# Causal attention in a two-layer decoder: 32-row score tiles and one batch item a step

## The edit

Each step now handles one batch item: all 16 heads at once. Q is taken in four 32-row tiles of two heads, K in two masked copies ("edges"), so a matmul gives 2 x 100 columns, and the two chunks write two halves of a bank; four banks hold the 1600 score columns. One maximum, one subtraction and one exponential cover them. The probabilities are turned in two groups of eight heads through the same two banks, the parts of all 16 heads go through one bank, and an item's heads, their transpose and its projection share one bank, with the projection three steps after the scores. Rows, rotated rows, Q, K and V of the next pair share another. The mask of the next item is written at the end of the step. In the mixture stage ScalarE applies the first normalisation, and normed rows go straight to their place in `x1`, so that their copy is gone. The loops of both causal stages and of the rotation stage are written out.

```diff
-SCORE_UNITS = LANES * DC
-TILE_ROWS = 2 * ROWS
-BLOCKS = TILE_ROWS // HD
+EDGES = 2
-ROUNDS = HEADS_OF_UNIT // HEADS_OF_ROUND
-PROBS_RING = 2
+ROUNDS = NH // HEADS_OF_ROUND
+HEADS_OF_BANK = DC * EDGES
+BANKS_OF_TURN = 2
+HEADS_OF_TURN = BANKS_OF_TURN * HEADS_OF_BANK
...
-        out_bank, side, other, route_bank = g.psum[:, 4, :], g.psum[:, 5, :], g.psum[:, 6, :], g.psum[:, 7, :]
+        parts_bank, spare_bank, make_bank, out_bank = g.psum[:, 4, :], g.psum[:, 5, :], g.psum[:, 6, :], g.psum[:, 7, :]
...
+        def steps_of(even, odd):
+
+            for k in range(1 - AHEAD, PAIRS + 5):
+                even(k, k * LANES)
+                odd(k, k * LANES + 1)
...
-            def score(of, i):
...
-                for j in range(2):
-                    nc.tensor.matmul(scores(j), g.ident_b[0:S, 0:S], g.causal[:, :], start=True, stop=False)
-                for j in range(2):
-                    last = nc.tensor.matmul(scores(j), t.qT[tile_rows(j), of.buf, c, lane, :], t.kT[tile_rows(j), of.buf, c, :, lane, :], start=False, stop=True)
-                last.then_inc(a[i].scores_ready, 1)
+            def mask(b):
+                if b > 0:
+                    pe.wait_ge(s.shifted, b)
+                for r in range(RG):
+                    nc.tensor.matmul(g.psum[0:S, r, 0:HEADS_OF_BANK * S], g.ident_b[0:S, 0:S], g.causal[:, :], start=True, stop=False)
+
+            def scores(b):
+                p, lane = at(b)
+                pe.wait_ge(s.q, p + 1)
+                pe.wait_ge(s.k, p + 1)
+                for c in range(DC):
+                    for r in range(RG):
+                        last = nc.tensor.matmul(g.psum[0:S, r, c * EDGES * S:(c + 1) * EDGES * S], t.qT[row_tile(r), p % TURNS, c, lane, :],
+                                                t.kT[row_tile(r), p % TURNS, c, :, lane, :], start=False, stop=(c == DC - 1))
+                last.then_inc(s.scores_ready, 1)
...
+            def turn_first(b, routed, put):
+                pe.wait_ge(s.probs, b + 1)
+                if b > 0:
+                    pe.wait_ge(s.parts, b)
...
+                turn_probs(b, 0).then_inc(s.first_ready, 1)
+
+            def turn_last(b):
+                pe.wait_ge(s.first_turned, b + 1)
+                turn_probs(b, 1).then_inc(s.last_ready, 1)
...
+            def turn_heads(b):
+                pe.wait_ge(s.heads, b + 1)
+                if b > 0:
+                    pe.wait_ge(s.added, b)
+                turn(nc, g, out_bank, t.heads[:, b % 2, :], DC).then_inc(s.headsT_ready, 1)
+
+            def project(b):
+                pe.wait_ge(s.headsT, b + 1)
+                if b + 1 < B:
+                    pe.wait_ge(s.heads, b + 2)
                 for c in range(DC):
-                    last = nc.tensor.matmul(other[0:S, 0:D], t.headsT[:, lane, c, :], w.proj[:, c, :], start=(c == 0), stop=(c == DC - 1))
+                    last = nc.tensor.matmul(out_bank[0:S, 0:D], t.headsT[:, c, :], w.proj[:, c, :], start=(c == 0), stop=(c == DC - 1))
...
+            # TensorE's order
+            def even(k, n):
+                if is_lane(n):
+                    scores(n)
+                if is_lane(n - 1):
+                    turn_first(n - 1, max(k - 2, 0) if mixture else 0, max(k - 3, 0) if mixture else 0)
+                if is_lane(n - 2):
+                    turn_parts(n - 2)
+                if is_pair(k + 1):
+                    make_rows(k + 1)
+                if is_lane(n - 1):
+                    turn_last(n - 1)
+                if is_lane(n - 3):
+                    project(n - 3)
+                if is_lane(n - 1):
+                    parts_by_v(n - 1)
+                if is_lane(n - 2):
+                    turn_heads(n - 2)
+                if is_pair(k + 1):
+                    make_rope(k + 1) if mixture else make_q(k + 1)
+                if is_lane(n + 1):
+                    mask(n + 1)
+                if is_pair(k + 1) and mixture:
+                    make_q(k + 1)
...
-            def keep_k(of):
-                act.wait_ge(s.k_ready, of.n)
-                for block_of in range(BLOCKS):
-                    last = nc.scalar.activation(t.kT[:, of.buf, :, block_of, :, :], by_both(other), ACT.Copy, scale=t.own[:, block_of:block_of + 1])
-                last.then_inc(s.k, 1)
+            def keep_k(p, edge):
+                act.wait_ge(s.k_ready, p + 1)
+                own = t.own[:, edge:edge + 1]
...
+                    last = nc.scalar.activation(t.kT[:, p % TURNS, :, edge, :, :], by_both(make_bank), ACT.Copy, scale=own)
+                if edge == EDGES - 1:
+                    last.then_inc(s.k, 1)
...
+            def apply(p):                                   # ScalarE, mixture stage
+                act.wait_ge(z.offset, p + 1)
...
+                for lane in range(LANES):
+                    nc.scalar.activation(t.y[:, p % TURNS, lane, :], g.x[:, p * LANES + lane, :], ACT.Identity, bias=u.offset[:, lane, :], scale=m1.rstd[:, lane, :]).then_inc(s.y, 1)
...
+            # VectorE
+            def peak(b):
+                dve.wait_ge(s.scores_ready, b + 1)
+                nc.vector.reduce_max(t.rowmax[:, b % 2, :].rearrange("s (r h) -> s r h", r=RG), all_scores, AX.X).then_inc(s.rowmax, 1)
+
+            def shift(b):
+                dve.wait_ge(s.rowmax, b + 1)
+                nc.vector.tensor_tensor(t.probs[:, b % 2, :, :].rearrange("s (r h) k -> s r h k", r=RG), all_scores,
...
```

More of the change, by code:

```diff
@@ L186, in causal_phase @@
         chunks = lambda ps: ps[:, 0:DC * S].rearrange("p (c s) -> p c s", s=S)
-        tile_rows = lambda j: slice(TILE_ROWS * j, TILE_ROWS * (j + 1))
-        x1_pairs = g.x1[:, :, :].rearrange("s (p l) d -> s p (l d)", l=LANES) if mixture else None
+        row_tile = lambda r: slice(ROWS * r, ROWS * (r + 1))
+        by_banks = lambda rows, banks: rows.rearrange("s (j h) k -> s j (h k)", j=banks)
+        half_of = lambda half: t.probsT[:, half * HEADS_OF_TURN:(half + 1) * HEADS_OF_TURN, :]
+        x1_row = (lambda b: g.x1[:, b, :]) if mixture else None
         block = ctx.enter_context(nc.Block())
[L191 to L217, removed]
+        is_lane, is_pair = (lambda b: 0 <= b < B), (lambda p: 0 <= p < PAIRS)
+        at = lambda b: (b // LANES, b % LANES)
+        place_of = lambda head: head % HEADS_OF_CHUNK // EDGES * HEADS_OF_BANK + head // HEADS_OF_CHUNK * EDGES + head % EDGES
+        def steps_of(even, odd):
+            for k in range(1 - AHEAD, PAIRS + 5):
+                even(k, k * LANES)
+                odd(k, k * LANES + 1)
         def tile_at(eng, quad, k):
@@ L300, in rope, with roots @@
[L300 to L307, removed]
+            def roots(p):
+                if not mixture:
+                    for lane in range(LANES):
+                        norm_root(nc, pool, g, m1, lane, p * LANES + lane + 1)
+                    return
+                n, both = (p + 1) * LANES, [S, LANES, 1]
+                if p > 0:
+                    pool.wait_ge(s.y, p * LANES)
+                pool.wait_ge(m1.done.meanvar, n)
+                nc.gpsimd.tensor_tensor(m1.vareps[:, :, :], m1.meanvar[:, :, 1:2], g.eps[0:S, :].unsqueeze(1).broadcast_to(both), ALU.add).then_inc(m1.done.vareps, LANES)
+                pool.wait_ge(m1.done.vareps, n)
+                nc.gpsimd.tensor_tensor(m1.rstd[:, :, :], m1.vareps[:, :, :], g.neg_half[0:S, 0:LANES].unsqueeze(2), ALU.pow).then_inc(m1.done.rstd, LANES)
+                pool.wait_ge(m1.done.rstd, n)
+                nc.gpsimd.tensor_tensor(u.centre[:, :, :], m1.meanvar[:, :, 0:1], m1.rstd[:, :, :], ALU.mult).then_inc(z.centre, 1)
+                pool.wait_ge(z.centre, p + 1)
+                nc.gpsimd.tensor_tensor(u.offset[:, :, :], u.centre[:, :, :], u.minus[:, :].unsqueeze(2), ALU.mult).then_inc(z.offset, 1)
@@ L308, in rope @@
+            def rope(p, lane):
+                b = p * LANES + lane
+                pool.wait_ge(s.y, b + 1)
+                if b > 0:
+                    pool.wait_ge(z.rope, b)
+                y = t.y[:, p % TURNS, lane, :]
                 y2 = y.rearrange("s (f two) -> s f two", two=2)
@@ L340, in run @@
-            def run(oldest, older, before, here, after, third):
+            def even(k, n):
+                if mixture:
+                    if is_lane(n - 4):
+                        second_root(n - 4)
+                    if is_pair(k + 1):
+                        add_bias(k + 1, 0)
+                    if is_lane(n - 4):
+                        first_norm(n - 4)
+                    if is_pair(k + 1):
+                        add_bias(k + 1, 1)
+                    if is_pair(k - 5):
+                        scatter(k - 5)
@@ L367, in _ @@
-            if mixture:
-                for lane in range(LANES):
-                    rope(FIRST, lane)
-            runs(pool, run)
+                if is_lane(n - 4):
+                    second_root(n - 4)
+                if is_pair(k + AHEAD):
+                    roots(k + AHEAD)
+                if is_pair(k + 2):
```

(230 more changed lines are left out.)

639 lines of the change are left out of this document (145 added, 494 removed).

## The computation

```python
# first causal stage; B, S, D = 32, 100, 256; 16 heads of 16 columns
y = layernorm(x)
q, k, v = split_heads(y @ w_qkv)
scores = where(causal, q @ k.T / sqrt(16), -inf)
x = x + merge_heads(softmax(scores) @ v) @ w_proj
...
# second causal stage (mixture)
y = layernorm(x)
q, k = rope(y) @ Wq.T + bq, rope(y) @ Wk.T + bk
v = y @ Wv.T + bv
attn_out = merge_heads(softmax(causal scores) @ v) @ out_proj_w.T + out_proj_b
x1 = layernorm(y + attn_out) * ln1_w + ln1_b
gates = softmax(x1 @ gate_w.T + gate_b); top_gates, top_idx = top_k(gates, 2)
x = x + layernorm(x1 + sum(top_gates * expert(x1)[top_idx])) * ln2_w + ln2_b
```

## The kernel as it stood

| what | value |
|---|---|
| three runs | 3547.43, 3552.45, 3552.91 us; median 3552.45 |
| profiled execution | 3555.66 us, its span 3553.8 us |
| granted TensorE clock, mean | 0.971 of full speed |
| first causal stage, 10 to 340 us | TensorE busy 309.78 of 330 us |
| second causal stage and its expert tiles, 820 to 1180 us | TensorE busy 334.89 of 360 us, VectorE 273.36, ScalarE 239.77, GpSimd 244.41 |

### One profiled run, no edit

How to read it: one execution, slowest core, us unless ns; L and a number is a source line. 1 busy time by engine, 2 the same in 40 slices (tenths; PEclk the granted TensorE clock), 3 DMA queues, 4 the chain that set the end, 5 groups by cost and what they waited for, 6 DMA issues and landing times. The chain is left out here.

```text
span 3553.8 us, 70619 instructions
## 1 busy us (share of the span) xinstructions
PE 3335.6 (94%) x25756; PEld 2368.0 (67%) x25757; DVE 1846.0 (52%) x5815; ACT 1660.7 (47%) x3507; POOL 1558.4 (44%) x2142
## 2 busy tenths in 40 slices
PE   8998899998999679999799999999999999999997
PEld 5665566665666554444477777777777688999986
DVE  4665777765888555665444544545454455111123
ACT  4654566665776126777355554555455421111111
POOL 1000444444776335553356666665566555000035
PEclk9999999999999779999899999999999999999998
DMA  8501111200000451000100000000000013999952
GB/s 276 202 0 27 41 41 41 53 17 13 19 20 19 116 156 28 17 19 10 43 8 8 14 8 8 8 14 8 8 8 8 1 32 99 325 324 326 326 194 77
DMA packets 111454, 262.80 MB, mean 74 GB/s; under 512 B 24003, under 2 KB 70240, under 8 KB 95840
## 3 DMA queue, kind: packets, MB, share of 16 engines
q1 hardware_dynamic: 90208, 224.70, 19.8%
q0 software_dynamic: 16384, 26.29, 2.7%
q10 hardware_dynamic: 4608, 8.39, 0.6%
HBM read 196.61 MB, written 62.65 MB: 73 GB/s over the span
## 5 line engine op out<-in xcount | busy, mean ns | idle before, releaser
L2412 POOL TENSOR_SCALAR wide_probs<-wide_probs,wide_inverse 100x361 f32<-100x361 f32 x512 | 605.1, 1194 | 0.1
L2679 ACT ACTIVATE wide_probs<-wide_probs,wide_least 100x361 f32<-100x361 f32 x512 | 300.9, 592 | 7.4 <-DVE wide_least L2776 7.4
L2776 DVE CUSTOM_DVE_ANT_0 wide_probs<-banks,wide_bias 100x361 f32<-100x361 f32 x512 | 251.7, 529 | 45.5 <-issue 40.3
L2464 PE MATMUL banks<-w_wide_v,wide_c 64*120 64x512 f32 (+1 forms) x1152 | 266.3, 591 | 0.9 <-DVE wide_v L2762 0.9
L2076 ACT ACTIVATE rot_h<-banks,w_rot_b 128x800 f32<-128x800 f32 x256 | 223.6, 924 | 87.7 <-PE banks L1950 84.3
L2458 PE MATMUL banks<-wide_c,w_wide_k 64*128 64x361 f32 x1536 | 256.8, 467 | 7.5 <-DMA wide_c<-in_ctxT 7.5
L2410 POOL TENSOR_TENSOR wide_hold_pool<-eps 100x1 f32<-100x1 f32 x256 | 49.9, 195 | 455.1 <-DVE wide_inverse L2782 455.1
L3220 ACT ACTIVATE tiles_hT<-banks 128x512 f32<-128x512 f32 x114 | 68.1, 597 | 348.2 <-PE banks L3136 348.2
L3136 PEld LDWEIGHTS banks<-tiles_xT,tiles_w 128*128 128x128 f32 x1824 | 214.1, 193 | 4.5 <-issue 1.6
L2491 PE MATMUL banks<-wide_kT,wide_qT 64*100 64x361 f32 x1024 | 208.7, 479 | 8.3 <-DVE wide_least L2776 6.6
L3136 PE MATMUL banks<-tiles_xT,tiles_w 128*128 128x128 f32 x1824 | 214.6, 276 | 1.2 <-DVE tiles_xT L3382 1.2
(11 more groups left out here) (465 smaller groups left out, 7586.8 us busy)
## 6 DMA issues: line engine op xcount, KB each, us to landing
tiles_w<-in_moe_w SPq DMA_DIRECT2D x114, 1024.0 KB, 5.1
slots<-zeros SPq DMA_DIRECT2D x58, 512.0 KB, 5.6
cross_c<-in_ctxT SPq DMA_DIRECT2D x32, 270.8 KB, 4.5
wide_c<-in_ctxT SPq DMA_DIRECT2D x32, 270.8 KB, 4.1
mix_kT<-slots SPq DMA_DIRECT2D x32, 256.0 KB, 4.4
slots<-mix_kT ACTq DMA_DIRECT2D x32, 256.0 KB, 4.2
tiles_rows<-slots SPq DMA_DIRECT2D x57, 128.0 KB, 4.8
slots<-tiles_out SPq DMA_DIRECT2D x57, 128.0 KB, 5.0
```

What stands on the lines that cost most here:

```text
L2412: last = nc.gpsimd.tensor_scalar(t.probs[:, i, j, :], t.probs[:, i, j, :], t.inverse[:, i, j:j + 1], None, ALU.mult)
L2464: last = nc.tensor.matmul(make_bank(unit, lane)[0:kw, :], t.c[rows_of(lane), of.buf, k, k0:k0 + kw], w.v[rows_of(lane), k, of.hf * BANK:(o ...
L2679: last = nc.scalar.activation(t.probs[:, i, j, :], t.probs[:, i, j, :], ACT.Exp, bias=t.least[:, i, j:j + 1], scale=-1.0, accum_out=t.rows ...
L2776: last = nc.vector.tensor_tensor_reduce(t.probs[:, i, j, :], scores(j), t.bias[:, :], -1.0, LARGEST, ALU.add, ALU.min, t.least[:, i, j:j + 1])
```

## Expected

The prediction took TensorE to bound both causal stages: 54 us saved on scores, less 8 us for hand-overs, leaves 46 us. It predicted 3506 us, 3465 to 3550 us 8 times in 10, with chance of faster 0.82.

## On the chip

About level: a run takes 0.42% less time than it did.

The changed kernel takes 3536.05 us (median of five, 3532.25 to 3540.03) against 3551.93 us before: ratio 0.9958, 95% interval 0.9944 to 0.9971. The time lies in the forecast range, but 16 us came off where 46 were forecast.

A forecast was written before the change was run, and what follows sets the result against it.

The forecast's parts named there:

- TensorE bounds both stages, and halving the score columns shortens them: Both causal stages: TensorE busy 167.63 of 170 and 193.69 of 200 us; half the score columns go, saving 54 us.
- an item's scores at 1.0 us: Score matmuls of both causal stages: 1.84 us an item falls to 1.0, saving 0.84 us on each of 64 items.
- mask, turns and product by V keep their TensorE work: Both causal stages: mask, turns, projections and product by V keep their TensorE work, so no saving was counted there.
- VectorE the next fullest engine: Both causal stages: VectorE comes next after TensorE, busy 102.83 of 170 us in the first and 165.19 of 200 in the second.
- The mixture stage gains as much, less a few us for new hand-overs: Second causal stage: the same 0.84 us saved an item as in the first, less its part of the 8 us charge.
- The hand-overs: Both causal stages: shared banks and no second copy of parts may make TensorE wait; 8 us charged in all.
- The slower case of the forecast: Shared banks make TensorE wait 1.5 us an item, 96 us against the 54; about 3595 us; chance of slower 0.11.
- The loops count for nothing: Removal of the loops, written out in the change: counted as no gain.

## Looking back

### Why the prediction was right for the first stage and wrong for the mixture stage

*TensorE bounds both stages, and halving the score columns shortens them: right in the first stage.* The forecast put an item's scores at 1.0 us, down from 1.84; they take 0.94. The first stage went from 332.2 to 297.8 us, more than the 27 us counted for it: a pair takes 16.7 us instead of 18.9, 1.1 us an item for the 0.84 forecast. The forecast had mask, turns and product by V keep their TensorE work; by the trace they did not. Mask and turning back of the parts in 170 us of the first stage, before and after:

```profile
L421 PE MATMUL banks<-causal,ident_b 100*100 100x400 bf16 x72 | 18.5, 337 | 2.4 <-DVE self_probs L874 2.4
L463 PE MATMUL banks<-ident,self_parts 128*100 128x128 f32 x72 | 14.9, 289 | 0.0
...
L426 PE MATMUL banks<-causal,ident_b 100*100 100x400 bf16 x84 | 17.7, 332 | 0.0
L472 PE MATMUL banks<-ident,self_parts 128*100 128x128 f32 x80 | 12.0, 272 | 0.0
```

At four matmuls an item, the mask fell from 1.03 to 0.84 us an item and the turning back from 0.83 to 0.60; the product by V fell from 19.4/18 = 1.08 to 18.5/21 = 0.88. Each is now one group of matmuls an item instead of two. (The forecast also called VectorE the next fullest engine; in the first stage ScalarE was, with 103.41 us against 102.83, which changes nothing in the sum.) With its mixture stage put back to the old code, the changed kernel ran 29 us faster than the kernel before.

*The mixture stage gains as much, less a few us for new hand-overs: this step failed.* It was to gain some 23 us and lost 23.1 (465.4 to 488.4 us). The forecast took no account of GpSimd's indirect stores of the rows to the experts' slots, which the new order issues just where the product by V ends and heads, rotated rows and Q follow through two shared banks. **The main cause is these stores: without them the new mixture stage takes 441.6 us, 46.8 less; without them the old one takes 455.3 us, only 10.1 less.** So the change makes the same 64 instructions 36.7 us dearer. Each of these is one traced execution; with stores, the old stage took 465.1 us in a second trace, and the new one 486.1 with only a norm of GpSimd's order moved. That the whole time still came out inside the forecast range is luck: the first stage gave more than was counted, which made up for the stage that went the other way.

*The hand-overs were sized too low.* Even without stores in either, the new stage is only 13.7 us shorter than the old one, 9 us less than forecast. In its stretch from the first to the last row maximum TensorE's work fell by 30.4 us (306.45 to 276.08), but its idle time grew by 10.4 (12.5 to 22.9). TensorE waits 8.0 us ahead of the projection and 4.1 ahead of the heads' transpose, the work that shares one bank; the old order has none there. The forecast charged 8 us for both stages together. The slower case of the forecast, 1.5 us of such waits an item or 48 us a stage, is refuted: with the same banks and no stores these waits are 12.1 us, and pairs hold 19.9 us.

*What the 46.8 us are.* Plain GpSimd products of the same length (4.9 us a pair) in the stores' place left the stage at 463.8 us. So at most 22.2 us come of GpSimd being taken there: 20.8 us a pair instead of 19.9, and 52.2 us instead of 42.2 from the last row maximum to the first load of an expert tile. A norm's root stands behind the stores in GpSimd's order: in one pair its input was ready at 1016.43 us and the root began at 1020.55, right behind the fourth store. It is "at most" because the plain products also kept VectorE busy 19 us longer, which the stores do not. The other 24.6 us or more come of the indirect stores themselves (with at most 2.6 us in which the first load of an expert tile waits for the last of them to land). Beside them the signal that the product by V is done comes about 1.86 us late, those of heads and rotated rows behind it are as late, and TensorE runs dry ahead of Q. In the old order the signal of the product by V is late too, by 1.62 us on average, but TensorE has projection, mask and scores to go on with; that order's stretch is only 4.5 us longer with the stores than without (322.9 against 318.4).

Moving the stores about 2 us later against TensorE's work, off the product by V, brought the kernel from 3536 to 3512 us with all work kept; moving only the norm that this passes left it at 3537.57 us. The stretch between the row maxima gained 24.0 us by it. The move also takes the norm's root out from behind the stores. As plain products in the old place cost that stretch 11.4 us (298.8 to 310.2), about 12.6 us or more are left to the late signals, if the two costs simply add up, which was not tested.

*The clock takes a part.* Behind TensorE's idle time in the mixture stage the granted clock falls: 0.57 in mean from 1020 to 1024 us, so for the most part at the lower of its two levels, 1.2 and 2.4 GHz. Three windows of the changed kernel around that idle time (length, busy time of TensorE, its weight loads, VectorE, ScalarE, GpSimd, granted clock, DMA share, GB/s):

```profile
1000.00:1010.00 10.00, 9.70 (x106) 7.86 (x104) 6.68 (x17) 7.04 (x13) 7.17 (x13) 1.00 0.01 2
1010.00:1020.00 10.00, 7.08 (x89) 5.34 (x90) 8.98 (x29) 4.68 (x11) 5.67 (x7) 1.00 0.09 25
1020.00:1024.00 4.00, 4.00 (x29) 2.96 (x28) 0.59 (x1) 2.04 (x4) 3.60 (x9) 0.57 0.16 45
```

Q's eight matmuls take 2.21 us there; with the stores moved they take 1.62 us, and the clock is 0.99 over the stretch between the row maxima. For the same work TensorE is busy 284.75 us of that stretch in the changed kernel, 279.61 with the stores moved and 276.08 without stores; by an estimate from these rows the clock's share is 5 to 9 us.

*The loops count for nothing: nearly right.* The rotation stage with its loop written out took 407.2 to 408.3 us in six traces, against 410.1 and 412.6 with the loop: 2 to 5 us.

### What to carry to other kernels

When a stage is set by one engine, sum what is taken off that engine, but then lay every burst of another engine, indirect stores above all, against the new order: a burst that cost 10 us in one order cost 47 in the other. An engine that idles for 2 us behind a producer drawn as finished has not had its signal. Whether the work or only the signal was late is told by the next group in the producer's order: if its signal is on time, the work was. Before a reordered stage is called slower, move the burst alone; here that gave 24 us.

### What was not expected of the hardware

Beside an indirect store issued by GpSimd, the signal that a group of TensorE's matmuls is done can come late, though the group reads and writes nothing of the store. It came late at 12 of 12 products by V in the changed kernel (32 matmuls each, mean 1.86 us), at 13 of 13 beside a store in the kernel before (16 matmuls of eight heads, mean 1.62 us), and with the stores moved at ten groups of scores (16 matmuls, mean 0.97 us). Groups close behind are late as well. It need not be a store: beside the indirect loads of the rotation stage, the signals of eight groups of the changed kernel (400 columns a matmul) were 0.4 to 1.15 us late. Not every group beside a store is late: with the stores moved, Q's eight matmuls run beside the first store of a pair, and in all ten pairs their signal came within 0.02 us of the drawn end. Plain GpSimd products in the same place delayed none, and neither did the other DMA traffic of the first stage, 176 GB/s between 60 and 230 us, where no signal of a product by V was over 0.05 us late.

In the kernel before, the work itself was not held up: in all 11 sequences of product by V, projection and scores beside a store, the scores' signal came 0.36 to 0.89 us behind that of the product, against 2.21 us without a store, and so at its usual time. In the changed kernel TensorE soon has nothing left to do behind the late signals, so its trace alone does not tell. The Trainium skill's "SBUF — State Buffer" (SBUF: two separate sides) says that TensorE never waits on another engine's port and that a DMA can't slow compute. The trace of the kernel before agrees, as its late signals had on-time work behind them. What holds the signals up was not tried and stays open.
